# First layers and router logits of four MoEs: fp32 products on 64 rows in place of fp16 halves

**Profiler page.** The page is one execution under the profiler, slowest core; times in us unless marked ns, Lnnn a source line. Parts: engine busy times, 40 slices in busy tenths (PEclk is TensorE's granted clock), DMA queues, the critical chain, the costliest instruction groups (busy, mean ns, idle before and its releaser), DMA issues. The chain is left out here.

```text
span 415.0 us, 8732 instructions
## 1 busy us (share of the span) xinstructions
PE 338.9 (82%) x3318; PEld 201.2 (48%) x3318; DVE 361.7 (87%) x1150; ACT 208.0 (50%) x367; POOL 114.6 (28%) x123
## 2 busy tenths in 40 slices
PE   6889959879979588799999988980389886788994
PEld 3356424435667334466666655650134333544764
DVE  4987896889998878999999999688987898987997
ACT  2584553224002316688887774530056346129992
POOL 4000020010000001688888866000000004404552
PEclk9998998999999869999999999996589989579998
DMA  8910000000000000000000000000000000000000
GB/s 327 407 56 2 0 5 0 2 1 0 2 0 0 2 1 2 0 4 2 2 2 3 2 2 2 2 0 1 2 0 2 0 0 16 19 2 1 3 27 27
DMA packets 3305, 9.59 MB, mean 23 GB/s; under 512 B 800, under 2 KB 1568, under 8 KB 3136
## 3 DMA queue, kind: packets, MB, share of 16 engines
q1 hardware_dynamic: 1792, 5.30, 3.3%
q10 hardware_dynamic: 1152, 3.42, 2.1%
q0 software_dynamic: 320, 0.33, 0.3%
HBM read 8.50 MB, written 0.52 MB: 22 GB/s over the span
## 5 line engine op out<-in xcount | busy, mean ns | idle before, releaser
L389 POOL TENSOR_TENSOR kvx_mem<-kvx_mem 128x512 f16<-128x512 f32 x64 | 74.6, 1167 | 96.7 <-ACT kvx_mem L549 96.7
L1563 PE MATMUL psum<-xs 128*128 128x512 f16 x149 | 43.0, 448 | 24.5 <-DVE bst L739 23.0
L1660 PE MATMUL psum<-w_high,kvx_mem 128*128 128x64 f16 x768 | 55.7, 193 | 2.3 <-POOL kvx_mem L389 1.6
L1629 PE MATMUL psum<-xs,w_high 128*128 128x512 f16 x128 | 49.2, 384 | 8.9 <-DVE kvx_mem L855 3.7
L1660 PEld LDWEIGHTS psum<-w_high,kvx_mem 128*128 128x128 f16 x768 | 50.9, 98 | 11.4 <-POOL kvx_mem L389 2.0
L1660 PE MATMUL psum<-w_low,kvx_mem 128*128 128x64 f16 x768 | 55.7, 193 | 0.0
L1660 PEld LDWEIGHTS psum<-w_low,kvx_mem 128*128 128x128 f16 x768 | 47.9, 98 | 8.8
L1630 PE MATMUL psum<-xs,w_low 128*128 128x512 f16 x128 | 49.0, 383 | 0.0
L544 ACT ACTIVATE kvx_mem<-psum 128x512 f32<-128x512 f32 x64 | 38.2, 597 | 20.8 <-PE psum L1630 20.8
L855 DVE SCALAR_TENSOR_TENSOR kvx_mem<-kvx_mem,psum 128x512 f32<-128x512 f32 x64 | 43.6, 682 | 1.9 <-ACT kvx_mem L544 0.9
L549 ACT ACTIVATE kvx_mem<-kvx_mem 128x512 f16<-128x512 f32 x64 | 39.6, 622 | 0.0
(11 more groups left out here) (362 smaller groups left out, 749.4 us busy)
## 6 DMA issues: line engine op xcount, KB each, us to landing
kvx_mem<-in_m SPq DMA_DIRECT2D x1, 2560.0 KB, 13.4
pack_l<-in_l ACTq DMA_DIRECT2D x1, 898.5 KB, 18.8
kvx_mem<-in_m SPq DMA_DIRECT2D x1, 768.0 KB, 18.5
pack_l<-in_l SPq DMA_DIRECT2D x1, 586.5 KB, 15.1
pack_x<-in_x SPq DMA_DIRECT2D x2, 256.0 KB, 4.4
pack_half<-in_half ACTq DMA_DIRECT2D x1, 512.0 KB, 12.6
pack_c<-in_c ACTq DMA_DIRECT2D x1, 512.0 KB, 14.8
kvx_mem<-in_m ACTq DMA_DIRECT2D x2, 256.0 KB, 17.8
```

What stands on the lines that cost most here:

```text
L389: nc.gpsimd.tensor_tensor(gl[:, n % DEPTH, :], gw[:, n % DEPTH, :], gh[:, n % DEPTH, :], ALU.subtract).then_inc(S["unit_low_pool"], 1)
L1563: T.matmul(bank[unused][:, :], xs[:, 0:P], xs[:, 0:512], start=True, stop=True)
L1629: T.matmul(dst[:, :], WH[name][:, P * un:P * un + P], x, start=True, stop=False)
L1660: mm = T.matmul(out_bank[:, at + 64 * t:at + 64 * t + 64], part[:, n % DEPTH, P * t:P * t + P], w[f"w2_{m}"][:, 64 * un:64 * un + 64], sta ...
```

**Old kernel.**

- time, median of 3 (us): 416.77 (415.28 to 418.68)
- profiled execution: time, span (us): 416.77, 415.0
- TensorE products busy (us): 338.9 (82%), 3318 instructions
- TensorE weight loads busy (us): 201.2 (48%), overlapping the products
- VectorE busy (us): 361.7 (87%)
- ScalarE busy (us): 208.0 (50%)
- GpSimd busy (us): 114.6 (28%)
- mean granted TensorE clock: 0.927
- second MoE, 167 to 245 us: TensorE, VectorE, ScalarE busy (us of 78): 73.72, 76.09, 60.11

**Task.**

```python
logits = tokens @ router_w.T            # top two of 8 or 16 experts
for e in range(E):
    h = gelu(tokens @ w1[e] + b1[e])    # 2nd MoE: silu(x @ w1[e]) * (x @ w2[e]), 16 experts
    y = h @ w2[e] + b2[e]
    out = out + combine[:, e:e + 1] * y
```

**Change tried.** The transposed tokens stay fp32 (`xc`, in the memory of `xs`). Two token tiles are transposed at once, so that one tile of a pair fills rows 0 to 63 and the other rows 64 to 127. First layers and router logits are fp32 products on 64 rows, one on each half of the array, into two neighbouring PSUM banks. The weights w1, wu and rw are used as they were loaded; only w2_1, w2_3, convw and cbT are still split. The consumers read their values in the new order of tokens. The last MoE issues its first layers by two units. Counts of warming products change.

```diff
-STAGED = ("m0", "m1", "m2", "m3")
+STAGED = ("m1b", "m3b")
...
-HIGHS = ["w1_1", "wu_1", "w2_1", "w1_3", "rw0", "w1_0", "rw1", "rw2", "w1_2", "rw3", "w2_3",
-         "convw", "cbT"]
+HIGHS = ["w2_1", "w2_3", "convw", "cbT"]
...
-TENSOR_LOWS = ["w1_1", "wu_1", "w2_1", "w1_3"]
+TENSOR_LOWS = ["w2_1"]
...
+        def rows_of(h):
+
+            return slice(64 * h, 64 * h + 64)
+
+        def slot(n, at, cols):
+
+            return psum[:, 1024 * (n % 2):1024 * (n % 2) + 1024].rearrange("p (h r) -> p h r", h=2)[:, :, at:at + cols]
...
+            def tokens_in(name):
+
+                act.wait_ge(S["tokens_T"], 2 * WHOLE.index(name) + 1)
+                nc.scalar.activation(xc[:, 0:512], bank[6], ACT.Copy).then_inc(S["tokens_act"], 1)
...
-            for name in HIGHS[0:2]:
-                weight_high(name)
-            low_pieces_in(0, 4)
-            for name in HIGHS[2:4]:
-                weight_high(name)
+            weight_high("w2_1")
...
+            def tokens_in(name):
+
+                dve.wait_ge(S["tokens_T"], 2 * WHOLE.index(name) + 2)
+                V.tensor_copy(xc[:, 512:1024], bank[7]).then_inc(S["tokens_vec"], 1)
...
-                V.scalar_tensor_tensor(gw[:, n % DEPTH, :], g[:, n % DEPTH, :], CSCALE / WSCALE, bank[2 + k % 2][:, :],
-                                       ALU.mult, ALU.mult).then_inc(S["weighted"], 1)
+                V.scalar_tensor_tensor(gw[:, n % DEPTH, :].rearrange("p (h r) -> p h r", h=2), g[:, n % DEPTH, :].rearrange("p (h r) -> p h r", h=2), CSCALE,
+                                       slot(k, 256, 256), ALU.mult, ALU.mult).then_inc(S["weighted"], 1)
...
-            weight_lows(["rw0", "w1_0", "rw1", "rw2", "w1_2", "rw3", "w2_3"])
+            weight_lows(["w2_3"])
...
+            def tokens_turned(name):
+
+                for j in range(2):
+                    for i in range(4):
+                        t = 8 * j + 2 * i
+                        if i % 2 == 0:
+                            pe.wait_ge(S["src_ready"], chunks * SPL.index(name) + 2 * j + i // 2 + 1)
+                        mm = T.transpose(bank[6 + j][:, P * i:P * i + P], xn[:, t:t + 2, :], ident)
+                    mm.then_inc(S["tokens_T"], 1)
...
-                    x = xs[:, 512 * c:512 * c + 512]
-                    names = [(f"w1_{m}", bank[k % hb])] + ([("wu_1", bank[2 + k % 2])] if cfg["swiglu"] else [])
-                    for name, dst in names:
-                        T.matmul(dst[:, :], WH[name][:, P * un:P * un + P], x, start=True, stop=False)
-                        mm = T.matmul(dst[:, :], WL[name][:, P * un:P * un + P], x, start=False, stop=True)
+                    if m in SPREAD and k >= 4:
+                        pe.wait_ge(S["act_out"], n - k % 2 - 2)
+                    w = slice(P * un, P * un + P)
+                    for name, at in ((f"w1_{m}", 0 if m == 1 else 256 * (k % 2)),) + ((("wu_1", 256),) if m == 1 else ()):
+                        for h in range(2):
+                            mm = T.matmul(bank[2 * ((k if m == 1 else k // 2) % 2) + h][:, at:at + 256],
+                                          K[name][rows_of(h), w], xc[rows_of(h), 256 * c:256 * c + 256],
+                                          start=True, stop=True, skip_group_check=True)
                     mm.then_inc(S["h_out"], 1)
+
+                def first_pair(k):
+
+                    q, un, _ = last_unit(k)
+                    if k >= 4:
+                        pe.wait_ge(S["unit_high"], added_before(3) + k - 2)
+                    for h in range(2):
+                        mm = T.matmul(bank[2 * (k // 2 % 2) + h], K["w1_3"][rows_of(h), P * un:P * un + P],
+                                      xc[rows_of(h), 512 * q:512 * q + 512], start=True, stop=True)
+                    mm.then_inc(S["h_out"], 2)
...
-                for x in range(NT):
-                    mm = project(bank[5][:, E * x:E * x + E], x, f"rw{m}")
+                for n in range(HALF):
+                    for h in range(2):
+                        mm = T.matmul(bank[4 + h][:, E * n:E * n + E], xc[rows_of(h), P * n:P * n + P],
+                                      K[f"rw{m}"][rows_of(h), :], start=True, stop=True, skip_group_check=True)
...
-            for n in range(4):
-                if n == 2:
-                    pe.wait_ge(S["qkv_in"], 7)
-                whole_weights(n)
-            warm_on_zeros(7, 5)
-            low_differences(0, 4, highs_only=True)
-            warm_on_zeros(5, 5)
+            pe.wait_ge(S["qkv_in"], 8)
+            warm_on_zeros(16, 5)
...
-            pe.wait_ge(S["weight_low_act"], 8)
-            low_differences(8, 12)
+            low_differences(0, 2)
             pe.wait_ge(S["norm_begun"], 2)
-            warm_on_zeros(16, 2)
+            warm_on_zeros(12, 2)
             pe.wait_ge(S["weight_low_act"], len(LOW_PIECES))
-            transposed("ln1")
+            tokens_turned("ln1")
             moe(0)
...
-            warm_for_norm(3, 20)
-            transposed("ln3")
+            warm_for_norm(3, 15)
+            tokens_turned("ln3")
             moe(1)
...
-            warm_for_norm(5, 18)
-            transposed("ln5")
+            warm_for_norm(5, 13)
+            tokens_turned("ln5")
...
-            warm_for_norm(7, 16)
-            transposed("ln7")
+            warm_for_norm(7, 11)
+            tokens_turned("ln7")
```

More of the change, by code:

```diff
@@ L42 @@
     "m0": [("w1_0", P, 512)],
-    "m1": [("w1_1", P, 2048), ("wu_1", P, 2048), ("w2_1", P, 1024)],
+    "m1": [("w1_1", P, 2048), ("wu_1", P, 2048)],
+    "m1b": [("w2_1", P, 1024)],
     "m2": [("w1_2", P, 512)],
-    "m3": [("w1_3", P, 1024), ("w2_3", P, 512)],
+    "m3": [("w1_3", P, 1024)],
+    "m3b": [("w2_3", P, 512)],
 }
@@ L57 @@
 DIRECT = [1, 3]
-SPLIT = [("r", "rw0"), ("m0", "w1_0"), ("r", "rw1"), ("m1", "w1_1"),
-         ("m1", "wu_1"), ("m1", "w2_1"), ("l2", "convw"), ("r", "rw2"), ("m2", "w1_2"), ("l2", "cbT"),
-         ("r", "rw3"), ("m3", "w1_3"), ("m3", "w2_3")]
+SPLIT = [("m1b", "w2_1"), ("m3b", "w2_3"), ("l2", "convw"), ("l2", "cbT")]
 SPLIT_COLS = 512
 PACK_OF = {name: pk for pk, name in SPLIT}
-HIGHS = ["w1_1", "wu_1", "w2_1", "w1_3", "rw0", "w1_0", "rw1", "rw2", "w1_2", "rw3", "w2_3",
-         "convw", "cbT"]
+HIGHS = ["w2_1", "w2_3", "convw", "cbT"]
 POOL_LOWS = ["convw", "cbT"]
-LOW_PIECES = [(name, slice(512 * n, 512 * n + 512), where)
-              for name, wheres in (("w1_1", (6, 7, 0, 1)), ("wu_1", (0, 1, 4, 5)), ("w2_1", (4, 5)), ("w1_3", (6, 7)))
-              for n, where in enumerate(wheres)]
-TENSOR_LOWS = ["w1_1", "wu_1", "w2_1", "w1_3"]
+LOW_PIECES = [("w2_1", slice(0, 512), 4), ("w2_1", slice(512, 1024), 5)]
+TENSOR_LOWS = ["w2_1"]
 VEC_LOWS = [name for name in HIGHS if name not in POOL_LOWS + TENSOR_LOWS]
@@ L133, in metaformer @@
         xs = sb("xs", [P, NT * P], fp16)
+        xc = xs[:, :].bitcast(fp32)
         bst = sb("bst", [P, NT, 6])
@@ L266, in metaformer @@
         SPL = ["ln1", "stk", "fln", "ln3", "ln4", "ln5", "ln6", "ln7"]
-        TRN = [x for x in SPL if x != "ln4"]
+        HALVED = ["stk", "fln", "ln4", "ln6"]
+        TRN = [x for x in HALVED if x != "ln4"]
+        WHOLE = ["ln1", "ln3", "ln5", "ln7"]
         units = [m["E"] * m["D2"] // P for m in MOE]
@@ L328, in _ @@
             sp.dma_start(packs["x"][:, HALF * C:NT * C], dram["x"][:, HALF * C:NT * C]).then_inc(loaded["x"], 16)
-            for pk in ("r", "m1", "l2", "m3"):
+            for pk in ("r", "m1b", "l2", "m1", "m3b", "m3"):
                 sp.dma_start(packs[pk], dram[pk]).then_inc(loaded[pk], 16)
@@ L478, in tanhs @@
                     t = slice(HALF * h, HALF * h + HALF)
-                    nc.scalar.activation(rm[1][:, t], rm[3][:, t], ACT.Tanh, scale=0.5 if m == 1 else 0.5 / WSCALE)\
+                    nc.scalar.activation(rm[1][:, t], rm[3][:, t], ACT.Tanh, scale=0.5)\
                         .then_inc(S["tanh_ready"], 1)
@@ L510, in moe @@
                         n = first_unit[m] + k
-                        act.wait_ge(S["h_out"], n + 1)
+                        act.wait_ge(S["h_out"], n - k % 2 + 2)
                         if n >= DEPTH:
                             act.wait_ge(S["second_out"], n - DEPTH + 1)
-                        nc.scalar.activation(g[:, n % DEPTH, :], bank[k % 4][:, :], ACT.Gelu,
-                                             bias=K[f"b1_{m}"][:, k % units[m]:k % units[m] + 1],
-                                             scale=1 / WSCALE).then_inc(S["act_out"], 1)
+                        nc.scalar.activation(g[:, n % DEPTH, :].rearrange("p (h r) -> p h r", h=2),
+                                             slot(k // 2, 256 * (k % 2), 256), ACT.Gelu,
+                                             bias=K[f"b1_{m}"][:, k % units[m]:k % units[m] + 1])\
+                            .then_inc(S["act_out"], 1)
                         if k == 3:
@@ L543, in moe @@
                             act.wait_ge(S["second_out"], n - DEPTH + 1)
```

(116 more changed lines are left out.)

11 lines of the change are left out of this document (3 added, 8 removed).

**Estimate beforehand.** TensorE was taken as the bound in the second MoE, where the change acts longest. Losses of plus 9.0 us and savings of minus 7.8 us gave plus 1.2 us; the forecast was 418 us, 409 to 429.

**Effect.** Change in run time: +4.5%.

The changed kernel took 435.11 us (median of 4 runs, 434.72 to 436.18) against 416.15 us for the kernel before beside it; the ratio is 1.0449 with a 95% interval of 1.0398 to 1.05. It is slower by 19 us. The profiled execution took 434.72 us, its span 432.9 us, at a mean granted TensorE clock of 0.91.

A forecast was written before the change was run, and what follows sets the result against it.

The forecast's parts named there:

- two pairs then cost 0.94 to 1.0 us instead of 0.87: Second MoE, first layer of a unit: two fp32 pairs replace four fp16 passes; taken as 0.11 us more a unit.
- plus 7 us: Second MoE: the loss from 0.11 us more a unit, over 64 units.
- a lone pair had shown 0.54 us: Pairs with 256 columns at the earlier kernel's start: 0.47 us a pair in a row, 0.54 us where one stands alone.
- The strongest way to slower: Each change between half-array fp32 and whole-array fp16 drains the array, 0.25 us a unit, 428 us; slower by over 1%: 0.40.
- plus 1.5 us: Last MoE: its 16 unit pairs lose about 0.1 us each.
- plus 0.5 us: First and third MoE: a small loss, since they wait for other engines.
- minus 1.8 us: Start: without two weight differences holding TensorE, the first layer's output product comes about 1.8 us sooner.
- minus 3.0 us was said for the first MoE's transposes and splitting together: First MoE: 2 us from token transposes no longer delayed by four weight differences, 1.0 us from dropped token splitting.
- minus 3.0 for the other three: Ahead of each later MoE: 1.0 us saved by dropping token splitting, part of minus 4 us for four MoEs.
- some of it back: Ahead of each MoE: fp32 transposes and router products return part of the 1.4 us of VectorE subtractions, leaving 1.0 us.

**Why the prediction was wrong.**

The prediction was 418 us, 409 to 429, from a sum of plus 1.2 us; the kernel took 435.11 us. Its direction in the second MoE was right and its size there about half; most of the savings set against it did not come. The MoEs' first layers, once fp16 products on all 128 rows, are now fp32 products on 64 rows, one on each half of the array (a pair).

- **The main cause: a unit of the second MoE lost 0.30 us, not 0.11.** That TensorE is the bound there held: it stayed busy for the whole of a stretch of 20 us while VectorE fell from 19.64 to 16.26 us. The step that failed is "two pairs then cost 0.94 to 1.0 us instead of 0.87" (a unit's first layer is two pairs), and the sum built on it, plus 7 us. It took the cost of pairs from a place where pairs follow pairs. In the second MoE every block of pairs stands between products on all 128 rows, and the trace shows 0.09 us more ahead of the block and 0.09 us more behind it. They stayed when the pairs were made fp16, and went when the fp32 products were put on all rows; with twice as many changes between halves and whole array, and the same products, the unit went from 1.63 to 1.94 us and the kernel to 453.11 us. The stage took 13.06 us more than before; with fp32 on whole rows, which leaves out half of each unit's hidden values, and so half of the products and loads, but streams the same columns, it took 4.51 us more. So 8.55 us of the 13 went when the array's division stayed as it was.

  Counting 64 equal units was wrong as well: in the kernel before, 46 of the 63 steps from unit to unit took 1.33 us and the others mostly waited, so by estimate the 0.30 us came some 46 times (13.8 us) and not 64 times (19.2 us).

  The Trainium skill, in TensorEngine Tiling (Array Packing), section Tiling Modes, says that changing the tiling mode drains TensorE. The trace agrees that each change costs time, 0.09 us in each of the two directions; that the wait is a drain is not shown. The other reading is a weight load that can't start early: at a change the load starts with its own pass, where on whole rows the short product's load starts 0.22 us ahead. The sizes fit that too, 0.19 us for an fp32 first load (0.09 ahead of the first round and 0.10 behind it), 0.10 us for an fp16 one. No run here separates the two.
- **The other part of the unit: the first fp32 load.** An fp32 load takes 0.19 us. With fp32 on halves the second round came 0.10 us late, with fp32 on whole rows the second pass 0.08 us late, with fp16 on halves 0.01 us; so this part goes with fp32, and the load, of which little or nothing lies ahead of its pass, is the likely reason. The prediction's rows held this (a lone pair had shown 0.54 us where 0.43 us stream), and its 0.11 us a unit was this part. The Trainium skill, in TensorE: Matmul & The Clock Gate, section "Weight-path perf modes — Fast Weight Load (FWL) and DoubleRow", has the fast weight load for inputs other than fp32. The trace agrees in direction: 187 ns at the median for each of an fp32 product's two loads, 98 ns for an fp16 load.
- **The strongest way to slower came nearest.** It said that each change between half-array fp32 and whole-array fp16 drains the array, at 0.25 us a unit and 428 us. The changes were the larger part, 0.18 to 0.22 us of the measured 0.30 us (0.22 by the unit of 1.41 us with fp32 on whole rows); the total it gave was too low because it kept the savings and the small sums for the other MoEs.
- **The last MoE: plus 1.5 us was said, plus 3.3 came.** Its pairs of units were taken to lose 0.1 us each; in the steady part they lost 0.30 us. The chain of waits of the kernel before runs through VectorE there, 2.01 us a pair; after the change it runs through TensorE at 2.31 us a pair (starts of first layers at 396.24 and 398.55). Two changes of the array's division stand there in each pair of units; what they cost was not tried in this stage.
- **The first and third MoE: plus 0.5 us was said, plus 3.3 came** (0.64 and 2.65). In the third, 2.06 of it fall between the logits and the first weighted unit (7.05 us before, 9.11 after). Eight passes of first layers took 2.08 us there, against 1.13 us in the second MoE, with the granted clock at 0.59 from 321 to 329 us (0.50, the lower of its two levels, until 327) where it was 1.00 in the same part of the kernel before (308.6 to 316.6 us). They stood ahead of the transposes of the gates. Which of the new instructions let the clock fall, or whether the warming products ahead of that MoE, 13 instead of 18, were too few, was not tried.
- **The start: minus 1.8 us was said for the output product of the first layer, plus 0.6 came, read at the norm statistics behind it.** The weight differences were gone, as said, but they had also kept TensorE at work. Without them it idled 3.15 us ahead of the gate products, the granted clock from 27 to 35 us was 0.57 instead of 1.00, and the gate products took 6.38 us instead of 3.69. With 13 products on zeros in that gap they took 3.69 us again, those statistics came 0.77 us sooner than in the kernel before (40.48 us against 41.25), and the kernel took 433.19 us. So part of the saving was there, and the clock took it back.
- **The tokens: minus 3.0 us was said for the first MoE's transposes and splitting together, 1.4 came; minus 3.0 for the other three, 0.9 came.** The subtractions went, as said, 1.4 us of VectorE each time. But the router products became 32 fp32 passes with loads of 188 ns, and VectorE's wait for the logits grew from 1.08 to 2.1 us ahead of each of the later MoEs. The prediction allowed for "some of it back" and took 1.0 us as left; what came back was 1.0 of the 1.4 us.

Added up, by stage (the last term is the mixing of the second layer): 13.1 + 3.3 + 3.3 + 0.6 - 1.4 - 0.9 - 0.1 = 17.9 us of span, where the prediction had plus 1.2 us.

**What to carry to other kernels.**

Rounds on array halves streamed here at the pace of whole-array products as long as they followed each other, but each block of them among whole-array products paid at its two ends, 0.09 us each and 0.1 us for a first fp32 load; so count the blocks, not the products, and ask whether the loop alternates. Then count how many turns of the loop really wait for that engine. A price taken from a run of like instructions holds for such a run only. And when work is taken off TensorE ahead of a dependent chain, look at what the gap does to its clock, since the saving can be lost there.

**What was not expected of the hardware.**

- In the changed kernel the two halves run in step: both passes of a round start within one hundredth of a microsecond, and behind the first one the rounds of fp32 on two halves follow each other as fp16 passes of 512 columns on all rows do (0.215 us apart). The arithmetic of the exchange was even; what a unit lost stood at the two borders and behind the first fp32 load.
- Across a change of the array's division no load was seen ahead of its pass: in the changed kernel the first fp32 load starts with its pass (190.47 us), and the first short product's load with its own (191.53 us). With fp32 on whole rows these loads start 0.03 and 0.22 us ahead.
- Router products of 8 or 16 columns stream next to nothing, and yet fp32 made them dearer: a pass took 253 ns at the median against 166 ns in fp16, and its load 188 ns against 96 ns.
